# A fused embedding, convolution and FFN kernel: the last spectral products move from GpSimd to VectorE

## The chip, the cores and the metric

The kernel runs on one core of one Trainium2 chip. The metric is the device time of one execution in microseconds (us). The profile is one execution, recorded by the hardware profiler. Engine names: TensorE (PE; its weight loads are PEld), VectorE (DVE), ScalarE (ACT), GpSimd (POOL), SyncE (SP).

## The reference, cut to what matters

The reference embeds 196 image patches and 512 text tokens for each of 8 batches (708 rows of 256 columns), adds a long-convolution block, and then adds an FFN block. The change touches the convolution: a causal convolution of `v` (708 x 256 a batch) with a generated filter `k`, done in the reference by FFT.

```python
def _causal_fft_conv(v, k, bias):
    length = v.shape[1]
    n = 2 * length
    vp = jnp.pad(v, ((0, 0), (length - 1, 0), (0, 0)))
    Vf = jnp.fft.rfft(vp, n=n, axis=1)
    Kf = jnp.fft.rfft(k, n=n, axis=0)
    out = jnp.fft.irfft(Vf * jnp.conj(Kf)[None], n=n, axis=1)[:, :length]
    return out + bias
...
u = x @ W_in + b_in
uc = _short_conv(u, short_w, short_b)
x0, x1, v = jnp.split(uc, 3, axis=-1)
v = v * x1
v = _causal_fft_conv(v, k, filter_bias)
y = v * x0
return y @ W_out + b_out
```

## The kernel before

The 708 rows are cut into NQ = 3 blocks of 236. Each block of `v` is transformed by matmuls with a cosine and sine matrix (`spectrum_v`, forward), the spectra of the blocks are multiplied with the filter's three block spectra and added up (`product`), and the inverse transform is again a set of matmuls (`inverse`). The frequencies are split into two halves, j = 0 and j = 1, so each batch has two rounds of products. Within a half, d is the distance between an output block and an input block: d = 0 (three blocks, multiplies of 118x1536), d = 1 (two blocks, 118x1024, called near where GpSimd has it) and d = 2 (one block, 118x512, far). A round for one d is: multiply the real part of the data with both parts of the filter (`t0`), multiply the imaginary part (`t1`), add `t0` to the sum `xf[j]` (L1099, for d > 0), subtract and add the halves of `t1` (L1102, L1103).

The work is a pipeline over batches: step i runs the front of batch i (embedding, first norm, convolution) and the back of batch i - 1 (second norm, FFN). Each engine has its own program, written out by hand in `step`; engines meet only through semaphores. Step 0 has a front alone and also prepares the weights, steps 1 to 7 have both (2 to 7 are a hardware loop), and the last step has a back alone.

Who makes the products before the change: VectorE has all of d = 0, and of d = 1 everything but one multiply; it also has all adds. GpSimd has the two far multiplies of each half (`far_product`, L1221 to L1227) and, for j = 1, the near multiply of the real part (L1267). The near and the far results stand in `uc_all`, the buffer of the gates.

The order on GpSimd in a step: two powers for the norms (L1240, L1244), low parts of the FFN activations for u = 2 to 7 (`at_low`, L1232; an FFN activation is held as a high and a low part for the matmuls), gate products (L1254), a bias add (L1259), far(j=0), low parts for u = 8 to 12, far(j=1), the near multiply, low parts for u = 13 to 15, and the add of the output bias to `h` (L1274). The near multiply waits until VectorE is done with the half j = 0. GpSimd waits for `vf_done`, ScalarE's copies of the forward spectrum.

On VectorE the step has, around the products: the low part of `vt` (L1047), an FFN output (`finish`, L1112), the products of both halves, another `finish`, the gate (`gate_y`, L1121), the residual and the second norm's statistics (L1132, L1136). In step 0 the FFN weights are scaled between the two halves (L1190) and after the gate (L1198).

On TensorE the step's second part is: forward transform j = 1 (L396), FFN up for u = 13 to 15 (L522), inverse(j=0) (L483), two tiles of the FFN down matmul (L540), inverse(j=1), output projection (L495), one more down tile. Inverse(j) waits for a count of `pw_done`, which each product instruction of VectorE raises (L477):

```python
pe.wait_ge(s.pw_done, 23 * i + 12 * j + 12 - j)
```

Of the kernel before, what the change touches and what calls it, by code (L numbers as in the profile page):

```python
# [10 lines left out]
ALU = mybir.AluOpType  # L11
# [38 lines left out]
def bc(ap, axis, n):  # L50

    ap = ap.unsqueeze(axis)
    shape = list(ap.shape)
    shape[axis] = n
    return ap.broadcast_to(shape)


class Semaphores:


    def __init__(self, sem):
# [74 lines left out]
        self.vt_done = sem("vt_done")  # L136
        self.vf_ready = sem("vf_ready")
        self.vf_done = sem("vf_done")
        self.near_done = sem("near_done")
        self.far_done = sem("far_done")  # L140
        self.pw_done = sem("pw_done")
        self.y_ready = sem("y_ready")
        self.y_done = sem("y_done")
# [24 lines left out]
def program(nc, a, out):  # L168
    with ExitStack() as ctx:
# [24 lines left out]
        kf = sb("kf", [T, 2, NQ, 2, D])  # L194
# [58 lines left out]
        ta = h2[:, :, :].rearrange("p (r q) c -> p r q c", r=2)  # L253
# [126 lines left out]
        def _(pe):  # L380
# [91 lines left out]
            def inverse(i, j):  # L472


                if j == 0:
                    pe.wait_ge(s.vf_done, 6 * i + 5)
                pe.wait_ge(s.pw_done, 23 * i + 12 * j + 12 - j)  # L477
                for q in range(NQ):
                    for k in range(2):
                        for f in (2 * j, 2 * j + 1):  # L480


                            o = mm(bk[:, q, k * BL:(k + 1) * BL], xf[j][:, f % 2, q, k * 128:(k + 1) * 128],  # L483
                                   idft[:, f, :], start=(f == 0 and k == 0), stop=(f == 3),
                                   skip_group_check=True)
                    if j == 1:
                        o.then_inc(s.y_ready, 1)
# [186 lines left out]
        def _(act):  # L674
# [57 lines left out]

            def spectrum_v(i, j):
                if j == 0:
                    act.wait_ge(s.pw_done, 23 * i)
                    act.wait_ge(s.o_ready, 3 * i)
                for n in range(3 * j, 3 * j + 3):
                    act.wait_ge(s.vf_ready, 6 * i + n + 1)
                    spectrum_out(n, (2 + n) % 4, s.vf_done)
# [117 lines left out]
        def _(dve):  # L857
# [209 lines left out]
            def product(i, j, d):  # L1067


                base = 23 * i + 12 * j + (0, 4, 9 - j)[d]  # L1070
                if d == 0:
                    dve.wait_ge(s.vf_done, 6 * i + 3 + 3 * j)
                if d == 0 and j == 0:
                    dve.wait_ge(s.y_ready, 3 * i)
                    dve.wait_ge(s.res_done, i)
                    dve.wait_ge(s.xt_ready, 3 * i + 3)
                nq = NQ - d
                x = xf[j][:, :, d:NQ, :]
                if d < 2:

                    t0 = x if d == 0 else ta[:, :, 0:nq, :] if j == 0 else near
                    t1 = tb[:, :, 0:nq, :]
                    for part, t in ((0, t0), (1, t1)):
                        if (j, d, part) == (1, 1, 0):
                            continue
                        if d and part == 1:
                            dve.wait_ge(s.pw_done, base)
                        v.tensor_tensor(t, bc(vf[:, j, part, 0:nq, :], 1, 2), bc(kf[:, j, d, :, :], 2, nq), ALU.mult  # L1088
                                        ).then_inc(s.pw_done, 1)
                    n = 2 - (j == 1 and d == 1)  # L1090
                    dve.wait_ge(s.pw_done, base + n)
                    if (j, d) == (1, 1):
                        dve.wait_ge(s.near_done, i + 1)
                else:
                    t0, t1 = far[:, j, 0], far[:, j, 1]
                    n = 0
                    dve.wait_ge(s.far_done, 4 * i + 2 * j + 2)
                if d:
                    v.tensor_tensor(x, x, t0, ALU.add).then_inc(s.pw_done, 1)  # L1099
                    n += 1  # L1100
                    dve.wait_ge(s.pw_done, base + n)
                v.tensor_tensor(x[:, 0], x[:, 0], t1[:, 1], ALU.subtract).then_inc(s.pw_done, 1)  # L1102
                v.tensor_tensor(x[:, 1], x[:, 1], t1[:, 0], ALU.add).then_inc(s.pw_done, 1)  # L1103
                dve.wait_ge(s.pw_done, base + n + 2)
# [104 lines left out]
        def _(pool):  # L1209
# [8 lines left out]
            pool.wait_ge(s.pwr_const, 2)  # L1218
            pool.wait_ge(s.loads_mats, MATS)

            def far_product(i, j):  # L1221

                pool.wait_ge(s.vf_done, 6 * i + 3 + 3 * j)
                pool.wait_ge(s.kf_steps, 12)
                for part in range(2):
                    g.tensor_tensor(far[:, j, part], bc(vf[:, j, part, 0:1, :], 1, 2), bc(kf[:, j, 2, :, :], 2, 1),  # L1226
                                    ALU.mult).then_inc(s.far_done, 1)  # L1227

            def at_low(c, lo, hi):
                for u in range(lo, hi):  # L1230
                    pool.wait_ge(s.f1_done, 16 * c + u + 1)
# [3 lines left out]
            def step(i, front, back):  # L1235
                c = i - 1
                if back:
                    pool.wait_ge(s.va2_done, 2 * i)
                    for a in (1, 0):
                        g.tensor_tensor(rs2[:, a, :], va2[:, a, :], mhalf[:], ALU.pow).then_inc(s.rs2_done, 1)  # L1240
                if front:
                    pool.wait_ge(s.va1_done, i + 1)
                    for lo, hi in ((0, 2), (2, NT)):
                        g.tensor_tensor(rs1[:, lo:hi], va1[:, lo:hi], mhalf[:, lo:hi], ALU.pow  # L1244
                                        ).then_inc(s.rs1_done, 1)
                if back:
                    at_low(c, 2, 8)
                if front:
                    for ch in range(2):

                        pool.wait_ge(s.u_done, 12 * i + 6 * ch + 4)
                        pool.wait_ge(s.u_edge, i + 1)
                        vv = uc[:, 4:6, ch * CH:(ch + 1) * CH]
                        g.tensor_tensor(vv, vv, uc[:, 2:4, ch * CH:(ch + 1) * CH], ALU.mult  # L1254
                                        ).then_inc(s.v_done, 1)
                if back:

                    pool.wait_ge(s.res_norm_done, 6 * i)
                    g.tensor_tensor(res[:], res[:], bc(fb2, 1, NT), ALU.add).then_inc(s.res_done, 1)  # L1259
                if front:  # L1260
                    far_product(i, 0)
                if back:
                    at_low(c, 8, 13)
                if front:
                    far_product(i, 1)
                    pool.wait_ge(s.pw_done, 23 * i + 12)
                    g.tensor_tensor(near, bc(vf[:, 1, 0, 0:2, :], 1, 2), bc(kf[:, 1, 1, :, :], 2, 2), ALU.mult  # L1267
                                    ).then_inc(s.near_done, 1)
                if back:
                    at_low(c, 13, 16)  # L1270
                if front:

                    pool.wait_ge(s.ln1_done, 6 * i + 6)
                    g.tensor_tensor(h, h, bc(bout, 1, NT), ALU.add).then_inc(s.h_bias_done, 1)  # L1274
# [104 lines left out]
```

## Time and profile before

| | us |
|---|---|
| median of 3 runs | 888.69 |
| lowest, highest run | 887.80, 892.85 |
| profiled execution: span from first to last instruction | 890.2 |
| TensorE busy, matmul | 747.5 (84%) |
| VectorE busy | 666.1 (75%) |
| GpSimd busy | 402.8 (45%) |
| ScalarE busy | 305.6 (34%) |
| mean granted clock of TensorE | 0.898 |

The profile gives the span of its execution and no separate device time for it; the span stands inside the range of the runs. "Busy" counts the time in which an instruction of the engine is under way, waits inside an instruction included, so an instruction that is held up looks like a long one. A timeline row gives start, duration, engine, line, operation and tiles (out<-in), and in brackets how long the engine was idle before it and what ended that.

### The profile page before, as it was taken

How to read it: one execution, taken by the hardware profiler on the slowest of the kernel's cores; microseconds unless marked ns; L12 is line 12 of the kernel's file. 1: busy time of each engine (PE TensorE's matmuls, PEld its weight loads, DVE VectorE, ACT ScalarE, POOL GpSimd, SP SyncE). 2: the span in 40 equal slices, each digit the busy share in tenths (PEclk: the TensorE clock that was granted, in tenths of full speed). 3: DMA queues.
4: the chain of work that ended last, by engine and by line, in shares of the span. 5: the costliest groups of instructions: out<-in, count | busy, mean ns of one | idle time of the engine just before them, and what ended most of it. 6: DMA issues, size and time to landing. Idle time of an engine off the chain costs nothing.

```text
span 890.2 us, 12344 instructions
## 1 busy us (share of the span) xinstructions
PE 747.5 (84%) x4400; PEld 691.5 (78%) x4400; DVE 666.1 (75%) x1007; ACT 305.6 (34%) x584; POOL 402.8 (45%) x225
## 2 busy tenths in 40 slices
PE   7787637897799959897789869897789779897788
PEld 5766536896689958896689859896689769896688
DVE  7979696669777796779687795779677886779620
ACT  1225101653036400743046400743046401732053
POOL 0201353349423781359334761369234861469043
PEclk9879768899899988998899988998899989998889
DMA  9400021001000000001000000001000100000001
GB/s 242 138 2 1 1 80 54 1 1 39 11 19 1 21 19 22 6 0 38 11 17 0 30 8 27 1 0 38 11 17 0 36 5 19 0 11 0 11 12 33
DMA packets 10049, 21.80 MB, mean 24 GB/s; under 512 B 855, under 2 KB 6851, under 8 KB 9386
## 3 DMA queue, kind: packets, MB, share of 16 engines
q1 hardware_dynamic: 9660, 20.22, 7.4%
q10 hardware_dynamic: 366, 1.27, 0.5%
q8 instruction: 15, 0.25, 0.1%
q14 instruction: 8, 0.07, 0.0%
HBM read 15.66 MB, written 5.80 MB: 24 GB/s over the span
## 4 chain that ended last, share of the span: by engine, by line
issue 36%; POOL 21%; DVE 17%; PE 15%; ACT 1%; POOLq 0%; DVEq 0%; ACTq 0%
POOL at L1232 7%; POOL uc L1226 4%; PE banks L522 4%; PE banks L455 3%; POOL h L1274 3%; PE banks L540 3%; DVE ln L1020 3%; DVE ln L1088 2%; POOL rs L1240 2%; DVE uc L1056 2%; POOL res L1259 2%; DVE xf L1099 2%; DVE xf L1103 2%; PE banks L483 2%; POOL rs L1244 1%
## 5 line engine op out<-in xcount | busy, mean ns | idle before, releaser
L483 PE MATMUL banks<-idft,xf 118*128 118x236 f32 x384 | 119.5, 489 | 95.0 <-DVE xf L1103 95.0
L1232 POOL TENSOR_TENSOR at<-full,at 128x354 fp32r<-128x354 f32 x112 | 156.6, 1416 | 88.1 <-ACT at L798 87.4
L483 PEld LDWEIGHTS banks<-idft,xf 118*128 118x128 f32 x384 | 101.4, 269 | 111.1 <-DVE xf L1103 83.8
L540 PE MATMUL banks<-fc,at 128*118 128x256 f32 x1152 | 147.4, 284 | 2.7 <-POOL at L1232 2.7
L540 PEld LDWEIGHTS banks<-fc,at 128*118 128x118 f32 x1152 | 140.0, 180 | 5.3 <-POOL at L1232 4.7
L522 PE MATMUL banks<-zt,fc 128*128 128x354 f32 x768 | 143.1, 345 | 0.6 <-DVE zt L1041 0.6
L522 PEld LDWEIGHTS banks<-zt,fc 128*128 128x128 f32 x768 | 135.1, 204 | 0.9 <-DVE zt L1041 0.9
L797 ACT ACTIVATE full<-banks,small 128x354 f32<-128x354 f32 x128 | 71.5, 558 | 154.9 <-POOL at L1232 103.9
L455 PE MATMUL banks<-xt,win 128*128 128x356 f32 x576 | 98.9, 329 | 0.8 <-issue 0.7
L455 PEld LDWEIGHTS banks<-xt,win 128*128 128x128 f32 x576 | 96.4, 192 | 2.2 <-issue 2.1
L1226 POOL TENSOR_TENSOR uc<-vf,kf 118x512 f32<-118x512 f32 x32 | 72.3, 2282 | 52.2 <-ACT vf L681 52.1
L396 PE MATMUL banks<-vt,dft 118*118 118x512 f32 (+1 forms) x432 | 84.0, 353 | 3.9 <-DVE vt L868 2.3
L1240 POOL TENSOR_TENSOR rs<-va,mhalf 118x6 f32<-118x6 f32 x16 | 22.5, 1420 | 141.4 <-DVE va L991 141.4
L396 PEld LDWEIGHTS banks<-vt,dft 118*118 118x118 f32 x432 | 69.6, 190 | 17.2 <-DVE vt L868 2.6
L1088 DVE TENSOR_TENSOR ln<-vf,kf 118x1536 f32<-118x1536 f32 (+1 forms) x32 | 81.0, 2533 | 0.8
L1056 DVE SCALAR_TENSOR_TENSOR uc<-banks,small,uc 128x354 f32<-128x354 f32 x96 | 55.4, 577 | 27.2 <-ACT uc L721 27.2
L699 ACT ACTIVATE h1t<-banks,small 128x196 f32<-128x196 f32 x16 | 5.9, 420 | 188.9 <-PE banks L406 188.9
L798 ACT ACTIVATE at<-banks,small 128x354 fp32r<-128x354 f32 x128 | 70.8, 553 | 0.0
L721 ACT ACTIVATE uc<-banks,gbias,small 128x354 f32<-128x354 f32 x96 | 61.8, 643 | 19.5 <-PE banks L455 19.0
L1059 DVE SCALAR_TENSOR_TENSOR uc<-banks,small,uc 128x354 f32<-128x354 f32 x96 | 56.3, 586 | 3.4
L1244 POOL TENSOR_TENSOR rs<-va,mhalf 118x2 f32<-118x2 f32 (+1 forms) x16 | 15.3, 968 | 96.1 <-DVE va L1011 96.1
L1088 DVE TENSOR_TENSOR xf<-vf,kf 118x1536 f32<-118x1536 f32 x16 | 29.3, 1829 | 37.3 <-ACT vf L681 29.0
(126 smaller groups left out, 1089.2 us busy)
## 6 DMA issues: line engine op xcount, KB each, us to landing
out<-res SPq DMA_DIRECT2D x21, 236.0 KB
xp<-in_x SPq DMA_DIRECT2D x8, 588.0 KB, 4.2
setup<-in_fc_q SPq DMA_DIRECT2D x2, 1024.0 KB, 6.2
setup<-in_fc_scales SPq DMA_DIRECT2D x2, 1024.0 KB, 8.9
proj<-in_proj SPq DMA_DIRECT2D x2, 635.2 KB, 14.9
ids<-in_ids SPq DMA_DIRECT2D x8, 128.0 KB, 6.9
w<-in_w SPq DMA_DIRECT2D x1, 768.0 KB, 11.1
vf<-in_win SPq DMA_DIRECT2D x1, 768.0 KB, 17.3
```

The lines of the kernel that those rows point to most:

```text
L396: o = mm(dst, dft[:, wp, r, 2 * j + p, :], vt[:, xq, r, q0:q1, :].rearrange("p q c -> p (q c)"), start=(r == 0 and (wp, xq) == PARTS[0]), ...
L455: o = mm(bk[:, (3 + u) % 4, 0:CH + 2], win[:, wp, k, m * 128:(m + 1) * 128], xt[:, xq, k, c * CH:c * CH + CH + 2], start=(k == 0 and (wp, ...
L483: o = mm(bk[:, q, k * BL:(k + 1) * BL], xf[j][:, f % 2, q, k * 128:(k + 1) * 128], idft[:, f, :], start=(f == 0 and k == 0), stop=(f == 3) ...
L522: o = mm(bk[:, up_bank(u), 0:CH], fc1[:, wp, k, m * 128:(m + 1) * 128], zt[:, xq, k, ch * CH:(ch + 1) * CH], start=(k == 0 and (wp, xq) == ...
L540: o = mm(bk[0:T, down_bank(t), (t % 2) * D:(t % 2 + 1) * D], at[:, ap, k, (t % 3) * T:(t % 3 + 1) * T], fc2[:, wq, k, :], start=(k == 0 an ...
L721: A(uc[:, m, ch * CH:(ch + 1) * CH], bk[:, (3 + u) % 4, 2:CH + 2], ACT.Identity, scale=gate[:, m, 3:4], bias=gbias[:, m, 0:1]).then_inc(s. ...
L797: A(full[:, u % 2, :], bank, ACT.Silu, bias=fb1[:, u % 8:u % 8 + 1])
L798: A(at[:, 0, u % 8, :], bank, ACT.Silu, bias=fb1[:, u % 8:u % 8 + 1]).then_inc(s.f1_done, 1)
L1056: v.scalar_tensor_tensor(out=dst, in0=bk[:, (3 + u) % 4, 1:CH + 1], scalar=gate[:, m, 2:3], in1=dst, op0=ALU.mult, op1=ALU.add).then_inc(s ...
L1088: v.tensor_tensor(t, bc(vf[:, j, part, 0:nq, :], 1, 2), bc(kf[:, j, d, :, :], 2, nq), ALU.mult).then_inc(s.pw_done, 1)
L1226: g.tensor_tensor(far[:, j, part], bc(vf[:, j, part, 0:1, :], 1, 2), bc(kf[:, j, 2, :, :], 2, 1), ALU.mult).then_inc(s.far_done, 1)
L1232: g.tensor_tensor(at[:, 1, u % 8, :], full[:, u % 2, :], at[:, 0, u % 8, :].bitcast(F32), ALU.subtract).then_inc(s.at_lo, 1)
```

## The change

GpSimd's far and near products are removed. VectorE makes them itself, in `product`, into the same buffers; the number of instructions that raise `pw_done` rises from 23 to 28 a batch, and the counts that TensorE and ScalarE wait for are adapted. The semaphores `far_done` and `near_done` go.

```diff
@@ inverse (TensorE)
-                pe.wait_ge(s.pw_done, 23 * i + 12 * j + 12 - j)
+                pe.wait_ge(s.pw_done, 28 * i + 14 * j + 14)
@@ spectrum_v (ScalarE)
-                    act.wait_ge(s.pw_done, 23 * i)
+                    act.wait_ge(s.pw_done, 28 * i)
@@ product (VectorE)
-                base = 23 * i + 12 * j + (0, 4, 9 - j)[d]
+                base = 28 * i + 14 * j + (0, 4, 9)[d]
...
-                if d < 2:
-                    t0 = x if d == 0 else ta[:, :, 0:nq, :] if j == 0 else near
-                    t1 = tb[:, :, 0:nq, :]
-                    for part, t in ((0, t0), (1, t1)):
-                        if (j, d, part) == (1, 1, 0):
-                            continue
-                        if d and part == 1:
-                            dve.wait_ge(s.pw_done, base)
-                        v.tensor_tensor(t, bc(vf[:, j, part, 0:nq, :], 1, 2), bc(kf[:, j, d, :, :], 2, nq), ALU.mult
-                                        ).then_inc(s.pw_done, 1)
-                    n = 2 - (j == 1 and d == 1)
-                    dve.wait_ge(s.pw_done, base + n)
-                    if (j, d) == (1, 1):
-                        dve.wait_ge(s.near_done, i + 1)
-                else:
-                    t0, t1 = far[:, j, 0], far[:, j, 1]
-                    n = 0
-                    dve.wait_ge(s.far_done, 4 * i + 2 * j + 2)
+                t0 = x if d == 0 else ta[:, :, 0:nq, :] if (j, d) == (0, 1) else near if d == 1 else far[:, j, 0]
+                t1 = tb[:, :, 0:nq, :] if d < 2 else far[:, j, 1]
+                for part, t in ((0, t0), (1, t1)):
+                    if d:
+                        dve.wait_ge(s.pw_done, base)
+                    v.tensor_tensor(t, bc(vf[:, j, part, 0:nq, :], 1, 2), bc(kf[:, j, d, :, :], 2, nq), ALU.mult
+                                    ).then_inc(s.pw_done, 1)
+                n = 2
+                dve.wait_ge(s.pw_done, base + n)
@@ GpSimd
-            def far_product(i, j):
-
-                pool.wait_ge(s.vf_done, 6 * i + 3 + 3 * j)
-                pool.wait_ge(s.kf_steps, 12)
-                for part in range(2):
-                    g.tensor_tensor(far[:, j, part], bc(vf[:, j, part, 0:1, :], 1, 2), bc(kf[:, j, 2, :, :], 2, 1),
-                                    ALU.mult).then_inc(s.far_done, 1)
@@ step (GpSimd)
-                if front:
-                    far_product(i, 0)
                 if back:
                     at_low(c, 8, 13)
-                if front:
-                    far_product(i, 1)
-                    pool.wait_ge(s.pw_done, 23 * i + 12)
-                    g.tensor_tensor(near, bc(vf[:, 1, 0, 0:2, :], 1, 2), bc(kf[:, 1, 1, :, :], 2, 2), ALU.mult
-                                    ).then_inc(s.near_done, 1)
                 if back:
                     at_low(c, 13, 16)
```

On VectorE, the rest of the half j = 1 after d = 0 reads before, in step 1 (`uc` is where near and far stand, `ln` is `t1`):

```order
L1088 TENSOR_TENSOR ln<-vf,kf 118x2x512
L1099 TENSOR_TENSOR xf<-xf,uc 118x2x512
L1102 TENSOR_TENSOR xf<-xf,ln 118x512
L1103 TENSOR_TENSOR xf<-xf,ln 118x512
L1099 TENSOR_TENSOR xf<-xf,uc 118x2x256
L1102 TENSOR_TENSOR xf<-xf,uc 118x256
L1103 TENSOR_TENSOR xf<-xf,uc 118x256
```

and after the change:

```order
L1082 TENSOR_TENSOR uc<-vf,kf 118x1024
L1082 TENSOR_TENSOR ln<-vf,kf 118x2x512
L1087 TENSOR_TENSOR xf<-xf,uc 118x2x512
L1090 TENSOR_TENSOR xf<-xf,ln 118x512
L1091 TENSOR_TENSOR xf<-xf,ln 118x512
L1082 TENSOR_TENSOR uc<-vf,kf 118x512 x2
L1087 TENSOR_TENSOR xf<-xf,uc 118x2x256
L1090 TENSOR_TENSOR xf<-xf,uc 118x256
L1091 TENSOR_TENSOR xf<-xf,uc 118x256
```

The near multiply (118x1024) and the two far multiplies (118x512 x2) have come in; the half j = 0 gains the two far multiplies alone.

On GpSimd, step 1 from the gate products to the end reads before:

```order
L1254 TENSOR_TENSOR uc<-uc 128x2x354 x2
L1259 TENSOR_TENSOR res<-res,biases 118x1536
L1226 TENSOR_TENSOR uc<-vf,kf 118x512 x2
L1232 TENSOR_TENSOR at<-full,at 128x354 x5
L1226 TENSOR_TENSOR uc<-vf,kf 118x512 x2
L1267 TENSOR_TENSOR uc<-vf,kf 118x1024
L1232 TENSOR_TENSOR at<-full,at 128x354 x3
L1274 TENSOR_TENSOR h<-h,biases 118x1536
```

and after, with the low parts of u = 2 to 7 ahead of it:

```order
L1212 TENSOR_TENSOR at<-full,at 128x354 x6
L1234 TENSOR_TENSOR uc<-uc 128x2x354 x2
L1239 TENSOR_TENSOR res<-res,biases 118x1536
L1212 TENSOR_TENSOR at<-full,at 128x354 x8
L1247 TENSOR_TENSOR h<-h,biases 118x1536
```

The five products are gone and the eight low parts follow one another; in step 0, which has no low parts, the bias add to `h` now stands right behind the gate products.

## Rows read from the trace of the kernel before

**Rows 1.** The page's first line.

```profile
span 890.2 us, 12344 instructions
```

**Rows 2.** The waits: engine, line, releaser, us in total, times, longest.

```profile
PE banks L483 <- DVE xf L1103: 95.0, 16, 13.7
```

**Rows 3.** Timeline of VectorE, products of batch 3: start us, us, instruction.

```profile
396.31 1.76 DVE L1088 TENSOR_TENSOR xf<-vf,kf 118x1536 f32<-118x1536 f32 x1 [4.14 <-ACT vf L681]
397.99 2.86 DVE L1088 TENSOR_TENSOR ln<-vf,kf 118x1536 f32<-118x1536 f32 x1
...
404.49 1.86 DVE L1088 TENSOR_TENSOR h<-vf,kf 118x1024 f32<-118x1024 f32 x1
...
417.39 3.96 DVE L1088 TENSOR_TENSOR ln<-vf,kf 118x1536 f32<-118x1536 f32 x1
...
426.60 4.29 DVE L1099 TENSOR_TENSOR xf<-xf,uc 118x1024 f32<-118x1024 f32 x1
...
433.41 0.42 DVE L1103 TENSOR_TENSOR xf<-xf,uc 118x256 f32<-118x256 f32 x1
```

**Rows 4.** Timeline of TensorE, the two inverse transforms of batch 3.

```profile
415.74 6.89 PE L483 MATMUL banks<-idft,xf 118*128 118x236 f32 x24 [5.28 <-DVE xf L1103]
...
433.88 8.04 PE L483 MATMUL banks<-idft,xf 118*128 118x236 f32 x24 [4.99 <-DVE xf L1103]
```

**Rows 5.** Timeline of GpSimd, the same stretch of batch 3.

```profile
396.36 5.65 POOL L1226 TENSOR_TENSOR uc<-vf,kf 118x512 f32<-118x512 f32 x2 [5.90 <-ACT vf L681]
401.97 8.97 POOL L1232 TENSOR_TENSOR at<-full,at 128x354 fp32r<-128x354 f32 x5
...
415.76 3.98 POOL L1267 TENSOR_TENSOR uc<-vf,kf 118x1024 f32<-118x1024 f32 x1 [1.42 <-DVE xf L1103]
```

**Rows 6.** Timeline of VectorE, step 0, products and what stands between and behind.

```profile
96.97 2.90 DVE L1088 TENSOR_TENSOR xf<-vf,kf 118x1536 f32<-118x1536 f32 x1 [8.10 <-issue]
...
106.59 1.22 DVE L1088 TENSOR_TENSOR h<-vf,kf 118x1024 f32<-118x1024 f32 x1
...
111.57 0.69 DVE L1099 TENSOR_TENSOR xf<-xf,uc 118x512 f32<-118x512 f32 x1
...
112.64 0.42 DVE L1103 TENSOR_TENSOR xf<-xf,uc 118x256 f32<-118x256 f32 x1
113.10 6.84 DVE L1190 TENSOR_SCALAR setup<-setup,small 128x1024 f32<-128x1024 f32 x2
...
119.93 1.74 DVE L1088 TENSOR_TENSOR xf<-vf,kf 118x1536 f32<-118x1536 f32 x1
121.60 1.75 DVE L1088 TENSOR_TENSOR ln<-vf,kf 118x1536 f32<-118x1536 f32 x1
123.38 5.13 DVE L1102 TENSOR_TENSOR xf<-xf,ln 118x768 f32<-118x768 f32 x1
128.44 0.95 DVE L1103 TENSOR_TENSOR xf<-xf,ln 118x768 f32<-118x768 f32 x1
...
143.03 2.28 DVE L1198 SCALAR_TENSOR_TENSOR setup<-setup 128x2048 f32<-128x2048 int32 x1
```

**Rows 7.** Timeline of GpSimd, step 0, near product and bias add.

```profile
113.14 2.41 POOL L1267 TENSOR_TENSOR uc<-vf,kf 118x1024 f32<-118x1024 f32 x1 [7.39 <-DVE xf L1103]
115.50 3.88 POOL L1274 TENSOR_TENSOR h<-h,biases 118x1536 f32<-118x1536 f32 x1
```

**Rows 8.** Busy time by stretch of batch 3; after the engines, PEclk is TensorE's granted clock.

```profile
410.50:415.70 5.20, 0.00 (x0) 0.00 (x0) 5.02 (x5) 1.06 (x3) 3.84 (x3) 0.71 0.18 67
433.90:437.50 3.60, 3.60 (x9) 3.12 (x10) 0.65 (x1) 0.00 (x0) 0.00 (x0) 0.50 0.07 15
437.50:441.80 4.30, 4.30 (x17) 3.78 (x17) 1.67 (x4) 0.00 (x0) 0.00 (x0) 0.71 0.12 43
```

**Rows 9.** Timeline of GpSimd, where VectorE does not stand in its way.

```profile
478.66 0.95 POOL L1232 TENSOR_TENSOR at<-full,at 128x354 fp32r<-128x354 f32 x1 [6.09 <-ACT at L798]
...
485.86 3.49 POOL L1259 TENSOR_TENSOR res<-res,biases 118x1536 f32<-118x1536 f32 x1
```

More of the change, by code:

```diff
@@ L138, in __init__ @@
         self.vf_done = sem("vf_done")
-        self.near_done = sem("near_done")
-        self.far_done = sem("far_done")
         self.pw_done = sem("pw_done")
```

## The prediction

> **What bounds the kernel now.** I read five views in this order: the page, the waits, the timelines of VectorE, GpSimd and TensorE over one batch step, the same over step 0, and the granted clock. The page gives the span, 890.2 us [rows 1]. The waits say what TensorE stands still for: 95.0 us in 16 waits of the inverse transform (L483) on VectorE's last product instruction (L1103) [rows 2]. No other wait of TensorE comes near it, so the spectral products are the one place where a faster VectorE moves the end. There are 16 such waits because each of the 8 batches has two halves, j=0 and j=1.
>
> The timeline of batch 3 shows how the step is built. VectorE starts the products at 396.31 and ends the last at 433.41 + 0.42 = 433.83 [rows 3]: 37.5 us without a gap. TensorE gets the first half at 415.74 after 5.28 us idle, and the second at 433.88 after 4.99 us idle [rows 4]. In between it runs inverse(j=0), 6.89 us, and two tiles of the second FFN matmul, and then waits. So the **end of the second half** sets the step: inverse(j=1), gate, output and second norm follow it one by one. The end of the first half has slack, 4.99 us.
>
> Within those 37.5 us the reader should compare durations of the same instruction. The 118x1536 multiply takes 2.86 and 3.96 us here [rows 3], but 1.74 and 1.75 us in step 0, where GpSimd did not hold it up [rows 6]. The 118x1024 multiply takes 1.86 us here and 1.22 us there. The 118x1024 add takes 4.29 us here; the multiply of the same size takes 1.22. GpSimd is at work at each of these moments [rows 5]: its near product starts at 415.76, has 3.98 us and ends at 419.74, and the VectorE multiply that began at 417.39 ends at 421.35, 1.61 us later, about its undisturbed length. It did nothing while GpSimd's instruction ran. GpSimd's far and near products are therefore paid for by VectorE although they stand on another engine.
>
> By the Trainium skill (SBUF — State Buffer, section Who interferes with whom) a VectorE instruction with two inputs in SBUF and a GpSimd instruction that reads SBUF hold a shared port one at a time, and the later one waits for the whole of the other. The rows agree in kind; in size they are somewhat below it, which the second rival takes up.
>
> **The change, part by part.** *The undisturbed cost of the products on VectorE.* From step 0: multiply, multiply, subtract, add of d=0 take 1.74 + 1.75 + 0.95 + 0.95 = 5.4 us (the subtract is priced as the add of its size). The d=1 product and the adds of d=2 run undisturbed from 106.59 to 112.64 + 0.42 = 113.06 [rows 6], 6.5 us. Two far multiplies (118x512) join them. Before, VectorE had none of that size; the nearest row is the 118x512 add, 0.69 us, and multiply and add move alike at the 118x1024 size (1.22 us). Two in a row overlap a little (the 1.74 us multiply at 119.93 is followed at 121.60, 1.67 us later), so they cost 1.3 us. Together 13.2 us a half, 26.4 us for both. Of these the moved ones are four far multiplies, 2.7 us, and one near multiply (118x1024), 1.2 us: **3.9 us are added to VectorE per step**, and 22.5 us were there already.
>
> *What GpSimd's instructions cost VectorE now.* 37.5 - 22.5 = 15.0 us of blocked time per step. By kind: a far product 2.86 - 1.75 = 1.1 us, four of them 4.2 to 4.4; the near product 3.96 - 1.75 = 2.2 us; the add of the output bias (L1274 in GpSimd) 4.29 - 1.22 = 3.1 us; one low part of the FFN activations (L1232) 1.86 - 1.22 = 0.64 us. There are eight of the last: 15.0 - 4.2 - 2.2 - 3.1 = 5.5, or 0.69 each, so the rows close. The change removes the far and near products: **6.5 us are taken away per step**.
>
> *The sum of a steady step.* After the change GpSimd has eight low parts and the bias add in the stretch. 26.4 + 8 x 0.67 + 3.1 = 34.9 us against 37.5: the second half ends 2.6 us earlier. Bounds: a low part costs 0.64 by its row and 0.69 by the closing sum, a far multiply 0.62 to 0.69; with a few tenths for where the collisions fall, 2 to 3 us. The far bound, a low part that blocks for its whole length, is the second rival.
>
> *Does TensorE follow?* The first half ends at 396.3 + 13.2 + 8 x 0.67 = 414.9 if all eight low parts fall into it (it ended near 415.7). Inverse(j=0), 6.9 us, and the two tiles, which before ended at 433.88 - 4.99 = 428.89 and so took 6.3 us behind it, end at 428.1; the second half ends at 431.2. TensorE still waits some 3 us, so the whole 2.6 us reach the end of the step. If that cover went, the gain would be cut by what inverse(j=0) or the tiles came late. GpSimd's first low part no longer stands behind the far products and starts before 401.97 [rows 5], and ScalarE's waits for it shrink; neither is on the path while TensorE waits for VectorE. The semaphore counts that L477 and L735 wait for change, the waits themselves do not. VectorE's five extra waits per step are in the measured intervals, since every product already ended with one. Seven steps (batches 1 to 7) give 7 x 2.6 = **18.2 us**.
>
> *Step 0.* Products (j=0) ran from 96.97 to 113.06, 16.1 us, against far products; now 13.2: minus 2.9. Then two scalings of the FFN weights (L1190) took 6.84 us [rows 6] while GpSimd ran the near product, 2.41 us, and the bias add, 3.88 us [rows 7]. Both leave that place: the near product is gone, and the bias add, which only stood behind it and its wait, moves up to just after GpSimd's gate products, while VectorE is splitting a PSUM tile. Undisturbed price of the two scalings: the 128x2048 instruction of L1198, 2.28 us, has their total of columns [rows 6], so 2.2 us, with 1.2 as the lower bound: minus 4.6. The second half takes the near and two far multiplies: plus 2.5. Its long subtract (5.13 us), blocked by GpSimd's split of the FFN weights, stays. Step 0 gives 2.9 + 4.6 - 2.5 = **5.0 us**, with all of it on the path (TensorE waits for this second half too).
>
> The last step has no products and does not change. Sum: 23.2 us, 890.2 - 23.2 = 867.0 for the profiled execution, whose span is all that is shown of its own time; it stands 1.5 us above the median of the runs, 888.69. Forecast against the median: **865.5 us**.
>
> **The rivals.** *1. The clock helps.* TensorE's granted clock falls in the idle stretch, and inverse(j=1) begins at 0.50, the 1.2 GHz level: 0.50 over its first 3.6 us and 0.71 over the next 4.3 [rows 8], so some 6.1 us are at the low level, work that takes 3.0 us at 2.4 GHz. If the shorter idle (3 us instead of 5) keeps the clock up, 3.0 us more go per step, 7 x 3.0 = 21: 844.5 us, or 855 if it happens in half the steps. Against it: before inverse(j=0) the clock fell with the idle stretch only partly over (0.71 in it) [rows 8].
>
> *2. The remaining GpSimd instructions block for their full length.* An undisturbed low part is 0.95 us, an undisturbed add over 118x1536 is 3.49 us [rows 9]. 26.4 + 8 x 0.95 + 3.5 = 37.5: nothing gained in steady steps, and 5.0 us in step 0: 883.7 us. That is also what the SBUF page's rule of the whole instruction would give. For it: the near product's 2.2 us is close to its length. Against it: the 0.64 of a low part.
>
> *3. Slower: VectorE is the bound and GpSimd's share was free.* If the long durations come from something else than GpSimd's far and near products (from the low parts and the bias add, which stay), VectorE only gets more work: 3.9 us a step on the path, 8 x 3.9 = 31: 920 us. It decides from the point where those five GpSimd instructions block VectorE for less than 3.9 us a step. Against it are the two rows that I trust most, 2.86 against 1.75 and 3.96 against 1.75; they alone give more than 3. The Trainium skill (Perfetto Trace Analysis, section Optimizing Scalar/DVE Operations) speaks for this side: work may be handed to GpSimd when VectorE is saturated; the same paragraph warns that the shared port may undo it, and the rows here bear out the warning.
>
> That the change does not do what it says is excluded by the order of instructions above.
>
> **How the numbers follow.** Forecast 0.57; the clock 0.22; full-length blocking 0.14; slower 0.07. The range 848 to 884 holds the forecast with its bounds (each step 2 to 3 us), the second rival and the nearer part of the first. About 0.5% (4.4 us) is what a measurement of this kernel can tell from no change: faster means below 884.2. Forecast, clock and half of the second rival lie there, 0.86; the other half and a weak form of the third are no change, 0.08; slower 0.06.
>
> **What would show it.** Right: a steady products stretch of about 35 us; 118x1536 multiplies at 1.75 except where a low part meets them (2.4) or the bias add does (4.8); the two scalings of step 0 near 2.2 us together; the waits of the inverse on VectorE near 70 us instead of 95.0, and still 16 of them. Wrong: a products stretch of 37 us or more (rival 2), or 41 (rival 3); TensorE reaching inverse(j=1) without a wait, which would mean that the bound has moved to it; inverse(j=1) at 5 to 6 us instead of 8.04 (rival 1).

## The result and the profile after

The changed kernel took 839.06 us (median of 4 runs, 836.01 to 840.62) beside 888.81 us for the kernel before on the same chip (887.8 to 892.85): a ratio of 0.943, interval 0.940 to 0.946. It gained 49.8 us where 23 were forecast, and 839.06 lies outside the range of 848 to 884. The profiled execution took 839.84 us, with a span of 838.0 against 890.2 [rows 1].

The page's first lines and its waits, kernel after:

```profile
span 838.0 us, 12334 instructions
PE 717.0 (86%) x4400; PEld 668.5 (80%) x4400; DVE 642.3 (77%) x1047; ACT 305.6 (36%) x584; POOL 281.7 (34%) x185
...
PE banks L481 <- DVE xf L1091: 74.0, 15, 11.9
```

The waits of the inverse came down from 95.0 us [rows 2] to 74.0, close to the 70 forecast. There are 15 of them, since in one step inverse(j=1) now starts without one that the view lists. Yet the time fell by twice the forecast, so the total of this wait can't be the account. Where it stands can: in steps 1 to 7 the waits before inverse(j=0) grew and those before inverse(j=1) nearly went. Timeline of VectorE, the products of batch 3, kernel after (start us, us, instruction):

```profile
377.53 1.76 DVE L1082 TENSOR_TENSOR xf<-vf,kf 118x1536 f32<-118x1536 f32 x1 [4.14 <-ACT vf L679]
379.21 1.75 DVE L1082 TENSOR_TENSOR ln<-vf,kf 118x1536 f32<-118x1536 f32 x1
...
395.32 3.52 DVE L1090 TENSOR_TENSOR xf<-xf,uc 118x256 f32<-118x256 f32 x1
...
399.21 1.76 DVE L1082 TENSOR_TENSOR xf<-vf,kf 118x1536 f32<-118x1536 f32 x1
400.89 1.75 DVE L1082 TENSOR_TENSOR ln<-vf,kf 118x1536 f32<-118x1536 f32 x1
...
407.00 1.22 DVE L1087 TENSOR_TENSOR xf<-xf,uc 118x1024 f32<-118x1024 f32 x1
...
412.06 0.42 DVE L1091 TENSOR_TENSOR xf<-xf,uc 118x256 f32<-118x256 f32 x1
```

Timeline of GpSimd, the same stretch:

```profile
381.88 8.83 POOL L1212 TENSOR_TENSOR at<-full,at 128x354 fp32r<-128x354 f32 x5 [10.21 <-ACT at L796]
390.94 3.80 POOL L1212 TENSOR_TENSOR at<-full,at 128x354 fp32r<-128x354 f32 x3 [0.23 <-ACT at L796]
394.71 3.86 POOL L1247 TENSOR_TENSOR h<-h,biases 118x1536 f32<-118x1536 f32 x1
```

Timeline of TensorE, the same step:

```profile
399.23 7.14 PE L481 MATMUL banks<-idft,xf 118*128 118x236 f32 x24 [7.55 <-DVE xf L1091]
406.03 6.00 PE L538 MATMUL banks<-fc,at 128*118 128x256 f32 x48
412.53 5.05 PE L481 MATMUL banks<-idft,xf 118*128 118x236 f32 x24 [0.49 <-DVE xf L1091]
...
442.13 0.62 PE L428 MATMUL banks<-small,ln 118*128 118x118 f32 x4 [0.65 <-DVE ln L1018]
442.52 2.19 PE L520 MATMUL banks<-zt,fc 128*128 128x354 f32 x12
```

The reader should see three things.

First, the whole stretch runs from 377.53 to 412.48, 34.95 us; forecast were 34.9. Both long multiplies of the first half, 2.86 us in one case before [rows 3], are at 1.76 and 1.75.

Second, the bias add to `h` is at another place. Before, the near product held it behind the first half, and VectorE met it at 426.60 (4.29 us for an add of 1.22) [rows 3]. Now nothing stands between it and the low parts, so it starts at 394.71 and meets a 118x256 subtract of the **first** half: 3.52 us instead of 0.42. The first half ends 21.7 us after its start, later than before (19.4), and the second half is left undisturbed: 13.3 us.

Timeline of GpSimd, kernel before, the bias add:

```profile
425.36 4.44 POOL L1274 TENSOR_TENSOR h<-h,biases 118x1536 f32<-118x1536 f32 x1
```

Third, TensorE therefore waits 7.55 us before inverse(j=0), which had slack, and only 0.49 us before inverse(j=1), which has none. And inverse(j=1) takes 5.05 us, not 8.04 [rows 4]. Busy time by stretch, kernel after (the last three figures are TensorE's granted clock, DMA share, GB/s):

```profile
396.50:403.20 6.70, 3.97 (x10) 3.46 (x11) 6.63 (x5) 0.00 (x0) 2.06 (x1) 0.51 0.03 9
403.20:412.50 9.30, 8.84 (x63) 8.43 (x62) 8.93 (x12) 0.00 (x0) 0.00 (x0) 0.98 0.00 0
412.50:417.40 4.90, 4.87 (x24) 4.66 (x25) 2.36 (x5) 0.00 (x0) 0.00 (x0) 1.00 0.08 23
```

The granted clock is at the 1.2 GHz level (0.51) at the end of the idle time and over the first part of inverse(j=0), and at the 2.4 GHz level by the time inverse(j=1) starts. Before, that one ran at 0.50 and 0.71 [rows 8]. It takes 5.05 us in all seven steady steps now, 7.80 to 8.12 before.

A second group gained in the same way: twelve FFN-up matmuls (128x354, u = 5 and 6) that stand behind the three transposes of the first norm of the next batch; called the up-matmuls below. Timeline of TensorE, kernel before, with the wait ahead of them:

```profile
465.22 0.62 PE L430 MATMUL banks<-small,ln 118*128 118x118 f32 x4 [1.65 <-DVE ln L1020]
466.49 0.62 PE L430 MATMUL banks<-small,ln 118*128 118x118 f32 x4 [0.65 <-DVE ln L1020]
466.87 3.55 PE L522 MATMUL banks<-zt,fc 128*128 128x354 f32 x12
```

They took 3.50 to 3.73 us in all seven steps; after the change 3.67 and 3.16 in the first two, 3.25 in the sixth, 2.19 in the other four, behind the same two waits. The granted clock over the group shown was 0.57 before, and over that of the same step after the change 1.00:

```profile
466.80:470.30 3.50, 3.50 (x17) 3.50 (x15) 1.32 (x3) 1.56 (x3) 0.46 (x1) 0.57 0.00 0
...
442.50:444.70 2.20, 2.20 (x16) 2.20 (x15) 1.27 (x3) 1.41 (x3) 0.00 (x0) 1.00 0.00 0
```

Timeline of VectorE in step 0, kernel after:

```profile
96.01 1.76 DVE L1082 TENSOR_TENSOR xf<-vf,kf 118x1536 f32<-118x1536 f32 x1 [6.93 <-ACT vf L679]
...
106.46 1.29 DVE L1082 TENSOR_TENSOR uc<-vf,kf 118x512 f32<-118x512 f32 x2
...
109.31 1.42 DVE L1178 TENSOR_SCALAR setup<-setup,small 128x1024 f32<-128x1024 f32 x2
...
114.17 5.19 DVE L1090 TENSOR_TENSOR xf<-xf,ln 118x768 f32<-118x768 f32 x1
...
127.78 0.42 DVE L1091 TENSOR_TENSOR xf<-xf,uc 118x256 f32<-118x256 f32 x1
```

From 96.01 to 128.20 it is 32.2 us, against 37.85 before (96.97 to 134.82): 5.7 us.

The account of the 52.2 us of span:

| place | gained, us |
|---|---|
| before the first product (96.97 to 96.01) | 1.0 |
| step 0, products and scalings, less inverse(j=1), 7.37 to 7.79 | 5.2 |
| seven steps, products stretch, 37.52 to 34.95 | 18.0 |
| seven steps, inverse(j=1), 56.2 to 35.4 in all | 20.8 |
| seven steps, the twelve up-matmuls, 25.0 to 18.8 in all | 6.1 |
| not assigned | 1.1 |

### The profile page after: what moved, and what is told of

Read it like the earlier page. It is cut to its first block, busy times and chain, and to the rows that moved or that the text cites. A ratio compares the mean times of both kernels' runs of the same rounds, so it can differ in the third digit from the quotient of the medians.

```text
span 838.0 us, 12334 instructions
## 1 busy us (share of the span) xinstructions
PE 717.0 (86%) x4400; PEld 668.5 (80%) x4400; DVE 642.3 (77%) x1047; ACT 305.6 (36%) x584; POOL 281.7 (34%) x185
## 4 chain that ended last, share of the span: by engine, by line
issue 42%; DVE 20%; PE 19%; POOL 15%; ACT 2%; DMA 0%; POOLq 0%; SPq 0%; ACTq 0%; DVEq 0%
POOL at L1212 6%; PE banks L520 4%; PE banks L538 3%; PE banks L453 3%; PE banks L394 3%; DVE ln L1018 3%; POOL h L1247 3%; DVE uc L1054 3%; POOL rs L1220 2%; POOL res L1239 2%; POOL rs L1224 2%; PE banks L481 2%; DVE ln L1082 1%; PE banks L428 1%; DVE uc L1057 1%
## 5 line engine op out<-in xcount | busy, mean ns | idle before, releaser
L1212 POOL TENSOR_TENSOR at<-full,at 128x354 fp32r<-128x354 f32 x112 | 141.8, 1284 | 154.5 <-ACT at L796 154.2
L481 PE MATMUL banks<-idft,xf 118*128 118x236 f32 x384 | 100.6, 429 | 74.1 <-DVE xf L1091 74.0
L481 PEld LDWEIGHTS banks<-idft,xf 118*128 118x128 f32 x384 | 87.1, 231 | 85.6 <-DVE xf L1091 63.6
L538 PE MATMUL banks<-fc,at 128*118 128x256 f32 x1152 | 145.6, 283 | 0.2 <-POOL at L1212 0.2
L520 PE MATMUL banks<-zt,fc 128*128 128x354 f32 x768 | 135.9, 333 | 0.6 <-DVE zt L1039 0.6
L520 PEld LDWEIGHTS banks<-zt,fc 128*128 128x128 f32 x768 | 128.8, 195 | 0.9 <-DVE zt L1039 0.9
L1220 POOL TENSOR_TENSOR rs<-va,mhalf 118x6 f32<-118x6 f32 x16 | 22.5, 1422 | 189.9 <-DVE va L989 189.9
L394 PE MATMUL banks<-vt,dft 118*118 118x512 f32 (+1 forms) x432 | 81.7, 346 | 5.1 <-DVE vt L866 3.7
L1057 DVE SCALAR_TENSOR_TENSOR uc<-banks,small,uc 128x354 f32<-128x354 f32 x96 | 56.2, 585 | 3.4
L1082 DVE TENSOR_TENSOR ln<-vf,kf 118x1536 f32<-118x1536 f32 (+1 forms) x32 | 52.9, 1653 | 0.0
L679 ACT ACTIVATE vf<-banks 118x512 f32<-118x512 f32 x54 | 30.9, 603 | 54.2 <-PE banks L394 54.2
L428 PE MATMUL banks<-small,ln 118*128 118x118 f32 x192 | 28.4, 286 | 23.2 <-DVE ln L1018 17.4
```

Of the source, the lines that this page charges most:

```text
L394: o = mm(dst, dft[:, wp, r, 2 * j + p, :], vt[:, xq, r, q0:q1, :].rearrange("p q c -> p (q c)"), start=(r == 0 and (wp, xq) == PARTS[0]), ...
L520: o = mm(bk[:, up_bank(u), 0:CH], fc1[:, wp, k, m * 128:(m + 1) * 128], zt[:, xq, k, ch * CH:(ch + 1) * CH], start=(k == 0 and (wp, xq) == ...
L538: o = mm(bk[0:T, down_bank(t), (t % 2) * D:(t % 2 + 1) * D], at[:, ap, k, (t % 3) * T:(t % 3 + 1) * T], fc2[:, wq, k, :], start=(k == 0 an ...
L1057: v.scalar_tensor_tensor(out=dst, in0=bk[:, (3 + u) % 4, 0:CH], scalar=gate[:, m, 1:2], in1=dst, op0=ALU.mult, op1=ALU.add).then_inc(s.u_d ...
L1212: g.tensor_tensor(at[:, 1, u % 8, :], full[:, u % 2, :], at[:, 0, u % 8, :].bitcast(F32), ALU.subtract).then_inc(s.at_lo, 1)
```

## The experiments

The theory after the result: the products gained what the sum said, and the rest is TensorE's clock, kept because GpSimd's shortened queue let the bias add slip from the second half into the first. The rival: the products that moved to VectorE are needed for it (fewer instructions on GpSimd, or the shorter stretch itself). The kernel before ran beside each group with medians of 890.46 us (first four), 891.31 (next two) and 890.26 (last two).

**The bias add held back.** The changed kernel, with the bias add in steps 1 to 7 behind the first half, as before:

```diff
                 if front:
+                    if back:
+                        pool.wait_ge(s.pw_done, 28 * i + 14)
                     pool.wait_ge(s.ln1_done, 6 * i + 6)
```

> The changed kernel, with GpSimd's bias add to h held back until VectorE has finished the half j=0 (steps 1 to 7). This is the arrangement that the prediction assumed: bias add in the second half. Theory A (what TensorE did right before inverse(j=1) decides its clock, and the bias add's place moved 3 us of wait from the second half into the first): products stretch still 35 us, first half ends about 18.6 us after its start instead of 21.7, TensorE waits about 4.5 us and then about 3 us, inverse(j=1) begins at a granted clock of 0.50 and takes 7.5 to 8.1 us, a step 95 to 96.5 us, time 860 to 868 us. Rival B (fewer products on GpSimd or a shorter stretch is enough to keep the clock up): inverse(j=1) takes 5.05 us as in the changed kernel, a step about 92 us, time 836 to 843 us.

Measured: 861.56 us, ratio 0.968 (0.966 to 0.969). Its timelines of VectorE and TensorE, batch 3, and the clock before and in inverse(j=1):

```profile
382.24 1.76 DVE L1082 TENSOR_TENSOR xf<-vf,kf 118x1536 f32<-118x1536 f32 x1 [4.14 <-ACT vf L679]
...
400.80 1.76 DVE L1082 TENSOR_TENSOR xf<-vf,kf 118x1536 f32<-118x1536 f32 x1
402.48 4.99 DVE L1082 TENSOR_TENSOR ln<-vf,kf 118x1536 f32<-118x1536 f32 x1
...
416.88 0.42 DVE L1091 TENSOR_TENSOR xf<-xf,uc 118x256 f32<-118x256 f32 x1
...
400.82 7.15 PE L481 MATMUL banks<-idft,xf 118*128 118x236 f32 x24 [4.44 <-DVE xf L1091]
...
417.35 6.73 PE L481 MATMUL banks<-idft,xf 118*128 118x236 f32 x24 [3.70 <-DVE xf L1091]
...
413.00:417.35 4.35, 0.65 (x6) 0.43 (x5) 4.11 (x9) 0.00 (x0) 0.00 (x0) 1.00 0.00 0
417.35:420.70 3.35, 3.35 (x12) 3.02 (x13) 1.50 (x3) 0.00 (x0) 0.00 (x0) 0.71 0.06 13
```

This is the arrangement that the prediction had in mind: first half 18.6 us, stretch 35.06, a wait of 3.7 before inverse(j=1). Its stretch is as long as the changed kernel's (34.95), and it is 22.5 us slower. Inverse(j=1) is at 6.73 to 7.68 us, the up-matmuls at 3.42 to 3.74 in every step. The time is as expected; inverse(j=1) is not quite: 7.5 us or more came in two steps of seven, and in batch 3 it did not begin at the low clock: the clock was at 1.00 over the idle time and fell within the inverse. The place of one GpSimd add decides over 22.5 us.

**The bias add early in the kernel before.** No product moved; in steps 1 to 7 the bias add stands right behind GpSimd's first far product:

```diff
                     far_product(i, 0)
+                if front and back:
+                    pool.wait_ge(s.ln1_done, 6 * i + 6)
+                    g.tensor_tensor(h, h, bc(bout, 1, NT), ALU.add).then_inc(s.h_bias_done, 1)
...
-                if front:
+                if front and not back:
                     pool.wait_ge(s.ln1_done, 6 * i + 6)
```

> The kernel before, with nothing moved to VectorE; only GpSimd's bias add to h goes from behind the last low part to behind far(j=0), in steps 1 to 7. Theory A: the products stretch stays 37.5 us, the first half ends 3.1 us later (22.5 us after its start), TensorE's wait before inverse(j=1) shrinks from 5.0 to about 1.8 us, the clock holds and inverse(j=1) takes about 5.05 us; a step falls by 3.0 us, or 4.4 if the FFN-up matmuls behind the second norm also stay at the high clock: 858 to 868 us. Rival B (the products have to leave GpSimd): inverse(j=1) stays near 8.0 us and the time at 885 to 891 us.

Measured: 869.17 us, ratio 0.976 (0.974 to 0.977). Inverse(j=1) of batch 3 and of batch 5:

```profile
427.37 6.70 PE L483 MATMUL banks<-idft,xf 118*128 118x236 f32 x24 [1.93 <-DVE xf L1103]
...
619.18 5.05 PE L483 MATMUL banks<-idft,xf 118*128 118x236 f32 x24 [1.90 <-DVE xf L1103]
```

The products take 37.6 us as before, and the first half 22.6 of it. TensorE waits 1.2 to 1.9 us before inverse(j=1), which takes 5.05 us in six of the seven steps and 6.70 in batch 3; the time is 1.2 us above the expected range. So the clock is gained without any product on VectorE: the rival falls.

**Matmuls in place of the wait.** The kernel before, with its wait filled and nothing else touched:

```diff
+FILL = 38
...
                     down(c, 3, 5)
+                if front and back:
+                    for n in range(FILL):
+                        mm(bk[0:T, 7, 0:D], fc2[:, 0, 0, 0:T], fc2[:, 0, 0, :], start=True, stop=True)
```

> The kernel before, with 38 extra matmuls (118x256, into a PSUM bank that is free then, results read by nobody) on TensorE between the FFN-down tiles and inverse(j=1) of steps 1 to 7, about 4.75 us of the 5.0 us wait there. VectorE and GpSimd are untouched. Theory A (clock): inverse(j=1) takes about 5.05 us at a granted clock of 1.00, VectorE's stretch stays 37.5 us; a step falls by 3.0 to 4.4 us, time 858 to 868 us. Rival C (the inverse got faster for another reason, such as its operands' place or less traffic of the other engines): it stays at 7.9 to 8.1 us, time 887 to 892 us.

Measured: 867.01 us, ratio 0.975 (0.972 to 0.977). Timeline of TensorE, batch 3, and the clock over inverse(j=1):

```profile
407.72 8.06 PE L484 MATMUL banks<-idft,xf 118*128 118x236 f32 x24 [5.28 <-DVE xf L1107]
415.44 6.00 PE L541 MATMUL banks<-fc,at 128*118 128x256 f32 x48
421.28 4.72 PE L589 MATMUL banks<-fc 128*118 128x256 f32 x38
425.88 5.05 PE L484 MATMUL banks<-idft,xf 118*128 118x236 f32 x24
...
425.80:431.00 5.20, 5.20 (x28) 4.86 (x27) 2.42 (x7) 0.00 (x0) 0.00 (x0) 1.00 0.08 24
```

VectorE's stretch is 37.5 us as before, and inverse(j=1) starts no earlier in it. It only runs at the higher clock (1.00): 4.95 to 5.05 us in all seven steps, 20.9 us in sum, and the up-matmuls 2.6 less in sum. Together 23.5, the gain measured. This isolates the clock as a cost of the wait itself. By the Trainium skill (TensorE: Matmul & The Clock Gate, section HAM oscillation — how this bites in real kernels), groups of matmuls too short against the waits between them start at the low clock each time, and the loop should be ordered so that the engine stays at the high one. The run agrees, with 3.0 us a step.

**The bias add out of the products.** The changed kernel, with the bias add right behind the one to `res`:

```diff
                     g.tensor_tensor(res[:], res[:], bc(fb2, 1, NT), ALU.add).then_inc(s.res_done, 1)
+                if front:
+                    pool.wait_ge(s.ln1_done, 6 * i + 6)
+                    g.tensor_tensor(h, h, bc(bout, 1, NT), ALU.add).then_inc(s.h_bias_done, 1)
                 if back:
                     at_low(c, 8, 13)
...
-                if front:
-                    pool.wait_ge(s.ln1_done, 6 * i + 6)
-                    g.tensor_tensor(h, h, bc(bout, 1, NT), ALU.add).then_inc(s.h_bias_done, 1)
```

> The changed kernel, with GpSimd's bias add to h moved to just behind the bias add to res, where GpSimd idles about 10 us and VectorE has no instruction with two SBUF inputs. Theory (each GpSimd instruction beside the products costs VectorE its length less some 0.3 us): the products stretch falls by 3.1 us to 31.9 us and with it the step by up to 3 us, to 818 to 825 us, if TensorE is ready in time (first half 18.6 us + inverse 7.1 us + two tiles 6.0 us = 31.7 us, just so) and the clock holds in inverse(j=1). Rival 1: the freed wait stands right before inverse(j=1) and the clock falls there, which gives 3 us a step back: 836 to 843 us. Rival 2: the bias add blocks something in its new place (the low part of vt, the first multiply): 830 to 843 us.

Measured: **815.49 us, ratio 0.915 (0.912 to 0.917)**, faster than both kernels and than the 818 to 825 us expected. GpSimd, VectorE and TensorE of batch 3:

```profile
362.36 3.51 POOL L1242 TENSOR_TENSOR h<-h,biases 118x1536 f32<-118x1536 f32 x1
...
363.43 0.69 DVE L1100 SCALAR_TENSOR_TENSOR res<-banks,res 118x512 f32<-118x512 f32 x1 [1.11 <-PE banks L538]
368.26 1.76 DVE L1082 TENSOR_TENSOR xf<-vf,kf 118x1536 f32<-118x1536 f32 x1 [4.14 <-ACT vf L679]
...
399.68 0.42 DVE L1091 TENSOR_TENSOR xf<-xf,uc 118x256 f32<-118x256 f32 x1
...
386.86 7.32 PE L481 MATMUL banks<-idft,xf 118*128 118x236 f32 x24 [4.44 <-DVE xf L1091]
...
400.15 5.05 PE L481 MATMUL banks<-idft,xf 118*128 118x236 f32 x24 [0.32 <-DVE xf L1091]
```

The add takes 3.51 us, about the 3.49 of the undisturbed add of its size [rows 9], beside a VectorE that reads PSUM or waits. The stretch shrinks to 31.84 us, the 3.1 us of the collision, and the wait before inverse(j=1) is 0.32.

**Step 0 alone.** The kernel before with the products on VectorE in step 0 and nowhere else (`zero` is true in step 0; the counts of `pw_done` are shifted to match):

```diff
-                if d < 2:
+                if d < 2 or zero:
...
-                if front:
+                if front and back:
                     far_product(i, 0)
```

> The kernel before, with the products moved to VectorE in step 0 alone (steps 1 to 7 keep far and near on GpSimd). Theory: step 0 gains what the prediction gave it, 2.9 us in the first half, 4.6 to 5.6 us in the two scalings, less 2.5 us in the second half: 5.0 to 6.0 us in all, and steps 1 to 7 keep 98.9 us: 882.5 to 885.5 us. Rival: the bias add that moves ahead blocks VectorE's low part of vt, or the next wait (weights of the second FFN matmul) takes the gain back: 886 to 890 us.

Measured: 884.21 us, ratio 0.990 (0.989 to 0.992), 7.1 us less. From the first product of step 0 to that of step 1 it takes 96.6 us, against 101.9 before, so 5.3 of it come from step 0. The first product starts 1.4 us earlier, which the edit doesn't explain: in the ten kernels of this study it starts anywhere from 94.2 to 97.6. The later steps (98.7 to 99.0) and their inverse(j=1) (7.95 to 8.21) are as before.

**The bias add out of the products, in the kernel before.** As two runs above, without the change itself:

```diff
                     g.tensor_tensor(res[:], res[:], bc(fb2, 1, NT), ALU.add).then_inc(s.res_done, 1)
+                if front and back:
+                    pool.wait_ge(s.ln1_done, 6 * i + 6)
+                    g.tensor_tensor(h, h, bc(bout, 1, NT), ALU.add).then_inc(s.h_bias_done, 1)
...
-                if front:
+                if front and not back:
                     pool.wait_ge(s.ln1_done, 6 * i + 6)
```

> The kernel before, with nothing moved to VectorE; GpSimd's bias add to h goes to just behind the bias add to res in steps 1 to 7, where GpSimd idles. Theory: the products stretch falls by the add's 3.1 us to 34.4 us, TensorE's wait before inverse(j=1) from 5.0 to 1.9 us, and with that short a wait the clock mostly holds, so 6 to 7 us a step go: 840 to 850 us. With the same clock the difference to the run that has both (815.5 us) should be the products' own share, 7 x 2.5 + 5.5 = 23 us, which gives 838.5. Rival: the clock falls in inverse(j=1) as before and only 3.1 us a step go: 866 to 869 us.

Measured: 845.33 us (838.05 to 849.5), ratio 0.945 (0.941 to 0.949). The profiled execution is the slowest of the four. Timeline of TensorE, batch 3:

```profile
402.86 6.85 PE L483 MATMUL banks<-idft,xf 118*128 118x236 f32 x24 [5.28 <-DVE xf L1103]
...
417.92 5.05 PE L483 MATMUL banks<-idft,xf 118*128 118x236 f32 x24 [1.93 <-DVE xf L1103]
```

The stretch is 34.44 us, the wait 1.2 to 1.9, and inverse(j=1) 5.05 in all seven steps. One GpSimd add in another place gives nearly as much as the whole change. With the products moved as well (the run before last) it is 29.8 us less; 18 of these are the 2.6 us of the products in each of seven steps, 5.3 step 0. The up-matmuls take 3.4 us less in sum; some 3 us are left that no run assigns, as much as the start of the first product moves from kernel to kernel.

**The waits of the first norm.** What keeps the clock of the up-matmuls was still open. Extra matmuls behind the first two of three transposes (`turn_front`: they belong to the first norm, though the expectations say second), in the kernel before with the first filler, and in the fastest kernel:

```diff
+FILL2 = 12, 4
...
                     turn_pair(j, j).then_inc(s.xt_ready, 1)
+                    if back and j < 2:
+                        pe.wait_ge(s.h_done, 3 * i + 3)
+                        for n in range(FILL2[j]):
+                            mm(bk[0:T, 3, 0:D], fc2[:, 0, 0, 0:T], fc2[:, 0, 0, :], start=True, stop=True)
```

> The kernel before with the 38 extra matmuls ahead of inverse(j=1), and in steps 1 to 7 also 12 and 4 extra matmuls of 118x256 behind the first and the second of the three transposes of the second norm (results read by nobody). In the kernel before, TensorE waits 1.65 and 0.65 us there, and the 12 up-matmuls behind take 3.50 to 3.73 us; in the changed kernel the same two waits stand there and the 12 take 2.19 in four steps of seven. Theory: these waits cost the clock in some steps, and filling them keeps it: the 12 up-matmuls take 2.2 in all seven, against 3.35, 3.20, 3.14, 2.18, 3.73, 3.47, 3.27 with the first filler alone, 7.1 us less, so 860 us against 867.0. Rival: the clock there follows from something earlier in the step (the wait before inverse(j=0), say): the 12 stay at 3.1 to 3.7 and the time at 867, or 869 if the fillers delay the transposes by 0.2 to 0.3 us a step.

> The changed kernel with the bias add behind the one to res, and in steps 1 to 7 the 12 and 4 extra matmuls of 118x256 in the waits of the second norm (results read by nobody). Theory (the waits cost the clock): the 12 up-matmuls take 2.2 us in all seven steps, against 3.72, 3.89 and 3.44 in three of them without the fillers: 4.5 us less, 811 us against 815.5. Rival: they stay above 3 in two or three steps and the time is 815 to 818.

Measured: 859.66 us (857.21 to 860.05), ratio 0.966 (0.963 to 0.969), and 814.07 us (813.09 to 814.18), ratio 0.915 (0.912 to 0.918). Timeline of TensorE in the first of the two, and the twelve in the second:

```profile
451.42 0.71 PE L446 MATMUL banks<-fc 128*118 128x256 f32 x4
452.47 0.62 PE L432 MATMUL banks<-small,ln 118*128 118x118 f32 x4 [0.33 <-DVE ln L1029]
452.85 2.18 PE L528 MATMUL banks<-zt,fc 128*128 128x354 f32 x12
...
430.03 2.19 PE L525 MATMUL banks<-zt,fc 128*128 128x354 f32 x12
```

In all seven steps of both kernels the twelve take 2.17 to 2.19 us. In the first that is the 7 us forecast. In the second the shorter time of the twelve that the theory named is there, but not its 811 us: the medians differ by 1.4 us and the runs overlap (812.61 to 817.42 without the fillers), so a gain in time is not shown.

## Why the prediction was wrong in size

*What bounds the kernel; the collisions; the sum.* Right. 34.9 us was forecast for the stretch, 34.95 measured; the bias add alone costs 3.1 us by two runs (34.95 to 31.84, 37.5 to 34.4). A far multiply takes 0.65 us, two 1.29, as priced. The 6.5 us of blocking that went and the 3.9 us that came are confirmed by the first experiment too, where the bias add stands as before.

*Step 0.* Forecast 5.0 us, measured 5.2 to 5.7. The first half is right (13.3 us for 13.2). The two scalings were mis-sized: 1.42 us instead of 2.2, near the lower bound. The row taken (L1198) reads int32 and has another form.

*"Does TensorE follow?"* **This step failed.** It let the first half end at 18.6 us, "if all eight low parts fall into it", and did not ask what moves up behind them. The order rows ahead of the prediction show it: the low parts follow one another with the bias add right behind. In step 0 the prediction said so; in the steady steps it left the add in the second half. The first half ended at 21.7, and inverse(j=0) with its two tiles ended 0.5 us ahead of the second half instead of 3. The cover just held. Nobody placed the add there: that its collision fell where there was slack was luck. What the sum did not hold is what the shorter wait gives back: 3.0 us a step in inverse(j=1). With the add held back, as the prediction had it, the kernel takes 861.6 us against 865.5 forecast; there inverse(j=1) gains 0.3 to 1.4 us, 6.6 in all, which had been taken as nothing.

*Rival 1, the clock.* Its price came true, 3.0 us a step, 21 in all; the runs show 20.8. Its condition did not: it stood at 0.22 with a shorter wait of 3 us, and behind the 3.5 to 4.1 us of the first experiment the inverse gained 0.9 us a step on average, not 3.0. What kept the clock in the changed kernel was a wait of 0.7 us or less, which the prediction did not foresee. The argument against it, the clock at 0.71 with the idle stretch partly over, was taken from a wait of 5 us and says nothing on one of 0.5. The range ended at 848, above this rival's own 844.5. What no part of the prediction held is the up-matmuls, 6.1 us: [rows 8] reads the clock around the inverses alone, and did not look at the 3.55 us group, which takes 2.19 at 2.4 GHz.

*Rivals 2 and 3.* Refuted: with full-length blocking the stretch would be 37.5 us, with GpSimd's share free 41.

*"What would show it."* The waits near 70 us, the 118x1536 multiplies at 1.75 and the stretch of 35 came out, and so they would have supported a forecast 26 us off. The two waits of a step come to the same total wherever the add stands (4.44 + 3.70 us in the first experiment, 7.55 + 0.49 in the changed kernel), so their total could not tell the two apart. Only the sign named for rival 1, inverse(j=1) at 5 to 6 us, told the difference. So a total of waits says nothing on which of them carries a cost behind it.

Open: why the same two waits (1.65 and 0.65 us) ahead of the up-matmuls cost the clock in every step before and in three of seven after. Filling them shows that the clock is lost through them, not what decides in which step.

## What to carry to other kernels

When a queue is thinned, walk down it and write down where each remaining instruction lands: here the gain from one bias add that slipped forward (22.5 us) was nearly as large as all that the moved products gained without it (28.9). Price a wait of TensorE with the matmuls right behind it, at both clocks; gather its waits ahead of a group that has slack, and keep them away from the one on the path. In this kernel GpSimd's bias add cost nothing beside VectorE work that reads PSUM, and 3.1 us beside work with two inputs in SBUF.

## What the runs showed of the hardware

- The wait just ahead of a short group of matmuls goes with its time. Inverse(j=1), 24 matmuls, took 7.80 to 8.21 us behind waits of about 5 us, 6.73 to 7.68 behind 3.5 to 4.1, 5.05 behind 1.2 to 1.9 in 13 of 14 cases (6.70 in one), 5.05 behind 0.9 and less. But the up-matmuls lost the clock behind 1.65 and 0.65 us, and in step 0 inverse(j=1) took 6.64 to 7.79 behind 11.9 to 14.4, so the length of the wait does not decide alone.
- A wait ahead of work with slack is cheap: inverse(j=0) took 7.14 us behind 7.55 us idle in the changed kernel, and the granted clock, 0.51 over 396.50 to 403.20, was at 0.98 from there to 412.50: it rose during inverse(j=0) and was back before the inverse that counts.
- A GpSimd add of 3.5 us (118x1536) costs a VectorE instruction with two SBUF inputs 3.1 to 3.2 us, whatever that instruction's own length (0.42 to 3.52, 1.75 to 4.99), and nothing to one that reads PSUM (0.69 us beside it, as elsewhere).
